# Edge attention: where VectorE's sequencer makes the addresses of a quad's sums

## What was changed

The order of calls in VectorE's loop body changes; no instruction is added or removed. The addresses of quad 0 are made behind `whole` instead of ahead of it; those of quad 1 behind `weigh(b, i, 3)`, those of quad 2 behind `weigh(n, i + 1, 0)`, those of quad 3 behind `weigh(n, i + 1, 1)`, each instead of right ahead of the quad's own first add (quad 3: ahead of `along`).

```diff
-                where = places(b, 0)
                 if more:
                     whole(n)
-                rescale(b, i, where)
-                add(b, 0, where, 0, 2)
+                first = places(b, 0)
+                rescale(b, i, first)
+                add(b, 0, first, 0, 2)
                 weigh(b, i, 3)
+                second = places(b, 1)
                 if more:
                     exponents(n)
-                add(b, 0, where, 2, QUAD)
-                where = places(b, 1)
-                add(b, 1, where, 0, 2)
+                add(b, 0, first, 2, QUAD)
+                add(b, 1, second, 0, 2)
                 if more:
                     weigh(n, i + 1, 0)
-                add(b, 1, where, 2, QUAD)
+                third = places(b, 2)
+                add(b, 1, second, 2, QUAD)
...
-                where = places(b, 2)
-                add(b, 2, where, 0, 2)
+                add(b, 2, third, 0, 2)
                 if most:
                     local(m)
                 if more:
                     weigh(n, i + 1, 1)
-                add(b, 2, where, 2, QUAD)
-                where = places(b, 3)
+                fourth = places(b, 3)
+                add(b, 2, third, 2, QUAD)
                 if most:
                     along(m)
-                add(b, 3, where, 0, 2)
+                add(b, 3, fourth, 0, 2)
                 if most:
                     joined(m)
                 if more:
                     weigh(n, i + 1, 2)
-                add(b, 3, where, 2, QUAD)
+                add(b, 3, fourth, 2, QUAD)
```

## The program it belongs to

```python
ft = (feat @ W).reshape(n, H, D)                       # 8 heads of 32
e = leaky_relu(a1[src] + a2[dst], negative_slope=0.2)
ex = exp(e - segment_max(e, dst)[dst])
alpha = ex / segment_sum(ex, dst)[dst]
out = elu(segment_sum(ft[src] * alpha[:, :, None], dst).reshape(n, H * D))
```

## Where the time went without the edit

| what | value |
|---|---|
| time, median of 3 | 10427.23 us (10411.32 to 10458.18) |
| the profiled execution, its span | 10384.29 us, 10382.6 us |
| VectorE busy | 3726.9 us (36%) |
| GpSimd busy | 5140.2 us (50%) |
| `weigh`, L1976 | x440, mean 1244 ns |
| `add`, L2007 | x1760, mean 425 ns |
| gathers of this stage, L1653 on GpSimd | x1760, mean 957 ns, 2168.4 us idle before them |

### Its profile

How to read it: one execution, slowest core, us unless ns; L and a number is a source line. 1 busy time by engine, 2 the same in 40 slices (tenths; PEclk the granted TensorE clock), 3 DMA queues, 4 the chain that set the end, 5 groups by cost and what they waited for, 6 DMA issues and landing times. The chain is left out here.

```text
span 10382.6 us, 92000 instructions
## 1 busy us (share of the span) xinstructions
PE 4998.8 (48%) x20272; PEld 3706.8 (36%) x20272; DVE 3726.9 (36%) x10912; ACT 2465.1 (24%) x5104; POOL 5140.2 (50%) x5407
## 2 busy tenths in 40 slices
PE   5233333333335655555656644444444444444459
PEld 4223333333334444444444422233332322232336
DVE  7222222222222222222222235455455555555521
ACT  4223333333321111111111122222222222222211
POOL 0566666666645555555655424444444444444321
PEclk7555555555555666666666666666666666666679
DMA  4222222222222222222222224444444444444320
GB/s 135 55 64 66 68 70 68 68 68 68 68 61 59 61 68 64 62 59 58 67 59 68 62 82 119 122 127 134 125 130 128 129 133 117 128 135 127 109 71 19
DMA packets 588848, 903.65 MB, mean 87 GB/s; under 512 B 170032, under 2 KB 314904, under 8 KB 588054
## 3 DMA queue, kind: packets, MB, share of 16 engines
q0 software_dynamic: 204288, 353.98, 14.6%
q1 hardware_dynamic: 218582, 334.15, 10.8%
q10 hardware_dynamic: 165440, 209.63, 5.9%
HBM read 712.32 MB, written 210.89 MB: 89 GB/s over the span
## 5 line engine op out<-in xcount | busy, mean ns | idle before, releaser
L1653 POOL DMA_INDIRECT att_rows<-ft_rows,edges x1760 | 1683.7, 957 | 2168.4 <-PE att_pm L1866 1511.4
L744 POOL DMA_INDIRECT nod_rows<-table,sources x1760 | 1671.0, 949 | 1365.8 <-issue 1254.2
L744 POOL DMA_INDIRECT conv_rows<-table,sources x1760 | 1674.1, 951 | 961.2 <-issue 502.3
L1866 PE MATMUL att_pm<-att_rows,att_sel 128*128 128x264 f32 x3520 | 1407.0, 555 | 564.0 <-DVE sums L2007 222.7
L978 PE MATMUL conv_pm<-conv_rows,conv_hot 128*128 128x64 f32 x3520 | 852.4, 424 | 1616.9 <-DVE conv_rows L914 989.7
L978 PEld LDWEIGHTS conv_pm<-conv_rows,conv_hot 128*128 128x128 f32 x3520 | 783.1, 328 | 1686.4 <-issue 1640.2
L1866 PEld LDWEIGHTS att_pm<-att_rows,att_sel 128*128 128x128 f32 x3520 | 860.3, 268 | 914.7 <-issue 316.4
L927 DVE TENSOR_TENSOR acc<-acc,conv_pm 128x64 f32 x1760 | 388.2, 221 | 1835.4 <-remote 1063.7
L1147 PE MATMUL nod_pm<-nod_rows,nod_sel 128*128 128x32 f32 x3520 | 653.0, 341 | 632.7 <-DVE nod_rows L1396 306.5
L832 ACT ACTIVATE conv_hot<-iota,edges 128x128 f32<-128x128 f32 x1760 | 537.5, 388 | 1524.3 <-remote 1208.1
L1410 DVE TENSOR_TENSOR acc<-acc,nod_pm 128x32 f32 x1760 | 330.7, 188 | 1579.7 <-remote 603.0
(11 more groups left out here) (386 smaller groups left out, 6855.4 us busy)
## 6 DMA issues: line engine op xcount, KB each, us to landing
selections<-conv_hot ACTq DMA_DIRECT2D x220, 512.0 KB
nod_sel<-selections SPq DMA_DIRECT2D x440, 256.0 KB
att_sel<-selections SPq DMA_DIRECT2D x440, 256.0 KB
att_bc<-places SPq DMA_DIRECT2D x110, 512.0 KB
conv_rows<-table,sources POOLq DMA_INDIRECT x1760
nod_rows<-table,sources POOLq DMA_INDIRECT x1760
att_rows<-ft_rows,edges POOLq DMA_INDIRECT x1760
ft_rows<-nod_ft ACTq DMA_DIRECT2D x25, 544.0 KB
```

The lines of the kernel that those rows point to most:

```text
L744: pool.indirect_dma_start(out=rows[:, k % SLOTS, :], out_offset=None, in_=table, in_offset=bass.IndirectOffsetOnAxis(ap=K.srct[:, k:k + 1] ...
L1653: pool.indirect_dma_start(out=rows[:, k % SLOTS, :], out_offset=None, in_=K.ftd, in_offset=bass.IndirectOffsetOnAxis(ap=sources[:, k:k + 1 ...
L1866: mm(pm[(b * SEGS + s) % LEAD][:, 0:WIDTH], sel[:, s, :], rows[:, slot(i, s), 0:WIDTH], start=True, stop=True).then_inc(mm_done, 1)
```

## Measured

The kernel now needs 2.9% less time.

The kernel with the change takes 10117.82 us (median of 10 runs, 10100.65 to 10163.63); the kernel before took 10427.42 us (10 runs) beside it. The ratio is 0.9707, 95% interval 0.9686 to 0.9728: faster by 2.9%, 309 us. The profiled execution has a span of 10093.4 us, 289 us less than the one before.

The account below looks back on a forecast made before the run. The loop was taken as gather burst, end of hole, then VectorE's and TensorE's work up to the block's eighth sum. Perhaps 0.1 us a block, 11 us in all, was to be gained, giving 10415 us, between 10130 and 10480.

Parts of the forecast that it names:

- What VectorE loses to making addresses: VectorE's address making: gaps of 0.78, 0.87 and about 0.8 us close at quads 1, 2, 3, about 2.45 us a block.
- What is saved ahead of the hole is taken up by it: Wait before `joined`: gaps closed at quads 2 and 3 only lengthen it, so the loop gains perhaps 0.1 us a block.
- The 14.90 us that the prediction gives the last gather: GpSimd's last of sixteen gathers was said to begin 14.90 us late, waiting for the matmuls to free the slots.
- The strongest way to slower: Some six blocks escaping the hole lose that: six times 11.2 us added, 10494 us; slower by over 0.5% had 0.15.
- The rival that gave nearly the right time: Hole before `joined` moves with VectorE, not the gathers: 270 us saved, 10157 us; faster by over 0.5% had 0.36.

## Review

### Why the prediction was wrong

The prediction was 10415 us, no change, with a range from 10130 us; measured were 10117.82 us, 2.9% less.

**The main cause.** Each block has a long wait of VectorE before `joined` (the hole), for the signal of TensorE's short set of matmuls `own_attention`, while GpSimd issues sixteen gathers in a row. In one block of four or five, those in which VectorE also divides the sums of a finished group (`quotients`), this hole collapsed from 11.62 to 2.17 us, and the block's period from 36.67 to 26.02 us. The 22 such blocks among 99 measured ones became 234 us shorter, and all 99 together 233 us. With the new order in the 24 blocks of this kind alone the kernel took 0.9754 of the time before (interval 0.9715 to 0.9793). There, two VectorE instructions that read two SBUF operands, the product of `quotients` and the scan of `along`, came to start shortly ahead of a gather, and stretched the third gather from 0.95 to 1.54 us and the sixth to 1.29 us. TensorE's signal of `own_attention` then got through in about 2 us. The trace before has the same link in its own blocks with `quotients`: in the nine where the gathers ahead of `own_attention` were held up by under 0.1 us in sum, the hole was 11.8 to 14.3 us; in the five where they were held up by 0.65 us or more, 4.7 to 9.2 us. That a hold-up of GpSimd is enough was tried by itself: with VectorE's order as before and GpSimd resting 0.65 us longer between two gathers of these 24 blocks, the hole there was 5.11 us and the kernel took 0.9900 (0.9867 to 0.9933) of the time before, some two fifths of what the new order gave in them; with the rest in every block it took 0.9532.

**What VectorE loses to making addresses: right in size.** The prediction had 2.45 us a block given back at quads 1, 2 and 3 and next to nothing at quad 0. Over a hundred blocks of the traces VectorE's idle fell by 2.5 us a block: it lost 1.47 us before the adds, 0.84 us before `along`, 0.86 us before the scan of `whole` and 0.17 us at the hole, and gained 0.63 us before `rescale` and 0.23 us before the scan of `local`.

**What is saved ahead of the hole is taken up by it: this step failed.** The prediction said that the hole ends with the row of gathers, so that what VectorE does between the eighth sum and the next hole is off the loop, and the gain is about 0.1 us a block. That held where nothing changed for the gathers: in the 11 blocks without any piece of a finished group the hole grew from 13.81 to 14.89 us and the period went from 32.84 to 32.92 us, as was said. In those with `scales` and `moments` 1.3 us a block was won, and in those with `quotients` 10.65 us. VectorE's instructions are on the loop after all, by way of the gathers that they hold up: I took the hole as the burst's length, whatever VectorE does, from one block's timeline, and did not look at the blocks that break the rule. Some did in the trace before, and I named them, blocks that escape the hole because VectorE arrives late. Eight of the 99 had a hole under 3 us, all with `row_weights` (the last piece of a finished group), and in each of them GpSimd itself had stood 1.6 to 2.0 us between its eighth and ninth gather, in place of 0.30. VectorE's lateness worked through that rest. (The 14.90 us that the prediction gives the last gather stand before the first one of the next row; nothing in its sum hangs on it.)

**The strongest way to slower, that blocks with a short hole lose it, happened too.** The prediction priced it at 67 us. In the 22 blocks with `row_weights` GpSimd's rest ahead of the ninth gather went from 1.35 to 0.30 us on average, the hole grew from 5.82 to 11.99 us and the period by 2.59 us, 57 us in all. It was outweighed.

**The rival that gave nearly the right time was not right for its reason.** It said that the hole moves with VectorE and 2.45 us a block make 270 us, near the measured 309. A hundred blocks do get 2.5 us shorter on the average, but by 10.65 us in 22 of them and by nothing or by 1.3 us in the rest, and by a loss in 22. Moving the addresses of quads 0 and 1 alone gave 0.9895, those of quads 2 and 3 alone 0.9845, which by size fits the plain sum of gaps; it was the sorting of blocks, and the new order in 24 of them, that told the two apart. That the two numbers lie close is luck. The holes of the two halves agree with the stretches: the first brings the product onto the third gather (hole 6.82 us in blocks with `quotients`), the second the scan onto a gather in 19 of 22 such blocks and the product in 12 (5.96 us).

**What stays open.** Why a signal of TensorE waits behind gathers that follow one another is not shown, only that it does and that rests shorten it; nor whether the issuing of the gathers or their data transfers hold it. A rest as long as the hold-up of the change was not tried, so that the hold-up is the whole of its gain in those blocks is argued, not shown. And the new order in the other 86 blocks alone gave 0.9871 (0.9836 to 0.9906), more than their periods in the trace of the whole change would give; there also the holes of blocks with no stretched gather were shorter, 10.3 us against 14.1 us, and no cause was found.

### What to carry to other kernels

When a wait repeats in every turn of a loop, measure it turn by turn and sort the turns by what else runs in them before judging what it hangs on; the turns that escape it can show its cause. Where GpSimd issues a long unbroken row of gathers, look for signals of another engine that come late behind it, and give GpSimd a place to wait: one wait for TensorE's signal between two sets of eight gathers took the kernel before to 0.9104 of its time, three times what the reordering gave. And a reordering that is tuned against such a hold-up need not survive its cure: with that wait in both, the new order was 2.5% slower than the old.

### What the hardware showed that was not expected

- TensorE's signals come late behind unbroken gathers. Before, with no gather held up ahead of `own_attention`, its signal took 14.6 us in the middle of the field (48 blocks); held up by 0.8 to 1.0 us in sum it took 2.5 us (16 blocks after the change). When GpSimd was made to wait for the signal between its two sets of eight (3.4 us on average between them), the hole was 3.2 us. While it is late, GpSimd and DMA go on; in the block of the trace before whose row of gathers starts at 8132.63, no other engine is busy from 8144.3 to 8155.4, and ScalarE's wait for TensorE's next signal ends within 0.1 us of VectorE's.
- A gather on GpSimd takes 0.95 us, and 1.54 or 1.29 us here when it starts 0.5 us into a product of 1.23 us or 0.2 us into a scan of 0.70 us that reads two SBUF operands; it then ends about 0.8 us behind that instruction. One that starts 0.2 us ahead of such an instruction is not stretched (8135.13, 0.95 us), and one that starts inside an instruction whose second operand is in PSUM is not either (0.95 us at most in 243 cases).
- A set of four addresses and counts costs VectorE's sequencer 0.8 us in the open behind an add, and nothing behind a weighing of 1.25 us (idle before quad 1's first add: 0.87 us before, 0.03 us after).
